# Attention over 32 images: scores accumulated product by product, and the last group transposed by TensorE

### What does this kernel compute?

```python
mean = jnp.mean(x, axis=(0, 2, 3), keepdims=True)
var = jnp.var(x, axis=(0, 2, 3), keepdims=True)
t = (x - mean) * jax.lax.rsqrt(var + EPS)
t = t * gamma[None, :, None, None] + beta[None, :, None, None]
t = t.reshape(B, C, H * W).transpose(0, 2, 1)
q, k, v = jnp.split(t @ W_kqv.T + b_kqv, 3, axis=-1)
attn = jax.nn.softmax(jnp.einsum('bnc,bmc->bnm', q, k) / scale, axis=-1)
o = jnp.einsum('bnm,bmc->bnc', attn, v) @ W_proj.T + b_proj
o = o.transpose(0, 2, 1).reshape(B, C, H, W)
return o + x
```

### What was edited?

Scores: the three products of a tile are issued each over both halves of 512 keys, where before each half got its three products in turn. Last group (63): its four tiles are no longer transposed blockwise and moved by DMA; TensorE transposes them into PSUM (32 transposes of 128x128), ScalarE rounds each tile out of PSUM, VectorE computes the rest, and the values are multiplied in two halves of 256 queries, each with 24 matmuls. VectorE scales and adds the residual by halves, and the last store is split in two, of which the second holds the last group. Head: 15 warm-up matmuls instead of 12, and the partial aggregation of the statistics happens two VectorE images and one ScalarE image earlier. Cut are declarations, and the other places where the last group is taken out of the usual path.

```diff
@@ -34,8 +34,12 @@
 PREVIOUS_LOW = 0
+LAST_TILES, LAST_SLOT = (0, 1, 3, 2), (PAIRS * PAIR_GROUPS - 1) % RING
+LAST_TURNS, LAST_HIGHS, LAST_LOWS = {16: 0, 17: 1, 18: 3, 20: 2}, {17: 0, 18: 1, 19: 3, 21: 2}, {18: 0, 19: 1, 20: 3, 22: 2}
+LAST_SUMS, LAST_READ, LAST_VALUES = 16, 20, 24
+HALVES = 2
 SMALL = 8
-WARM_UP = 12
+WARM_UP = 15
 PROBS = 2
@@ -46,7 +50,7 @@
 DVE_BATCHES = BATCHES - ACT_BATCHES
-LATE_DVE, LATE_ACT = 2, 1
+LATE_DVE, LATE_ACT = 4, 2
 EARLY_DVE, EARLY_ACT = DVE_BATCHES - LATE_DVE, ACT_BATCHES - LATE_ACT
...
@@ -151,7 +167,8 @@
         scores = [psum(f"scores{k}", [P, TOKENS]) for k in range(2)]
-        projected = [psum(f"projected{k}", [P, BANK]) for k in range(2)]
+        projections = psum("projected", [P, 2 * BANK])
+        projected = [projections[:, k * BANK:(k + 1) * BANK] for k in range(2)]
         value_sums = [psum(f"value_sums{k}", [P, BANK]) for k in range(2)]
...
@@ -308,12 +337,15 @@
                 pair_moves(pair, pair, last=pair == PAIRS - 1)
-            moves(PAIRS * PAIR_GROUPS - 1, 1, (PAIRS * PAIR_GROUPS - 1) % RING)
-            for parity in range(2):
-                store(PAIRS - 1, parity)
-
-            for parity in range(2):
-                sp.wait_ge(out_stored[parity], 16 * PAIRS)
+            store(PAIRS - 1, 0)
+            for half in range(BANKS):
+                sp.wait_ge(out_ready, (PAIRS - 1) * PAIR_GROUPS + GROUPS + half + 1)
+                at = x_slot(PAIRS - 1, 1) + half * BANK
+                sp.dma_start(out_v[:, BATCHES - 1, half * BANK:(half + 1) * BANK], x_in[:, at:at + BANK],
+                             ).then_inc(out_stored[1], 16)
+
+            sp.wait_ge(out_stored[0], 16 * PAIRS)
+            sp.wait_ge(out_stored[1], 16 * (PAIRS + 1))
...
@@ -407,11 +439,12 @@
                     batch_moments(rnd, k)
-                    if rnd == STAT_ROUNDS - 1 and k == ACT_SLOTS[0]:
+                    if rnd == STAT_ROUNDS - 2 and k == ACT_SLOTS[-1]:
                         nc.scalar.mul(batch_stats[:, 0:EARLY_ACT, 1:2],
...
                                       ).then_inc(early_ready, 1)
-            nc.scalar.mul(batch_stats[:, EARLY_ACT + 1, 1:2], neg_means[:, EARLY_ACT:EARLY_ACT + 1], -1.0,
+            nc.scalar.mul(batch_stats[:, EARLY_ACT + 1:, 1:2],
+                          neg_means[:, EARLY_ACT:].rearrange("p (b one) -> p b one", one=1), -1.0,
                           ).then_inc(act_stats_ready, 1)
...
@@ -504,29 +537,50 @@
-            def exponentials(tile, j):
+            def last_high_part(n):
+
+                act.wait_ge(last_turned, LAST_TILES.index(n) + 1)
+                act.wait_ge(highs_used, PAIRS * PAIR_GROUPS - 2)
+                act.wait_ge(pt_low_ready, (PAIRS * PAIR_GROUPS - 2) * BLOCKS)
+                nc.scalar.copy(pt_high[:, last_buf, n].rearrange("p m i -> p (m i)"), last_banks[n][:, :]).then_inc(last_high, 1)
+
+            def read_last_inverses():
+
+                g = PAIR_GROUPS - 1
+                act.wait_ge(inv_written[g % 2], 16 * PAIRS * 2)
+                act.dma_start(last_rows, inverses[g, 0:GROUP].rearrange("t a i -> (t a i)").partition_broadcast(P),
+                              ).then_inc(last_spread, 16)
+
+            def exponentials(tile, j, last=False):
                 act.wait_ge(max_ready, tile + 1)
-                after(act, turned_ready, tile - 1)
+                g, t = divmod(j, GROUP)
+                if not (last and g == PAIR_GROUPS - 1 and t >= PROBS):
+                    after(act, turned_ready, tile - 1)
                 s = j % SMALL
-                nc.scalar.activation(probs[:, j % PROBS, :], scores[j % 2][:, :], ACT.Exp, bias=neg_max[:, s:s + 1],
+                prob = last_probs[t] if last and g == PAIR_GROUPS - 1 else probs[:, j % PROBS, :]
+                nc.scalar.activation(prob, scores[j % 2][:, :], ACT.Exp, bias=neg_max[:, s:s + 1],
                                      scale=1.0, accum_out=row_sum[:, s:s + 1]).then_inc(exp_ready, 1)
...
                 for a in range(BLOCKS):
-                    event = lagged(pair, j, SLAB_LAG + a)
+                    event = lagged_slab(pair, j, SLAB_LAG + a)
                     if event:
...
                     write_inverses(event[0] * PAIR_GROUPS + event[1], event[1])
-                event = lagged(pair, j, READ_INVERSES_LAG)
+                event = lagged_slab(pair, j, READ_INVERSES_LAG)
                 if event:
...
                     lagged_act_moves(pair, phase, j)
+                    if j in LAST_HIGHS:
+                        last_high_part(LAST_HIGHS[j])
+                    if j == LAST_READ:
+                        read_last_inverses()
                     return
@@ -535,7 +589,7 @@
                         proj_high_part(batch + (parity + 1), Y0, 1 - parity)
-                exponentials(pair * PAIR + j, j)
+                exponentials(pair * PAIR + j, j, last)
                 lagged_act_moves(pair, phase, j)
@@ -641,10 +695,39 @@
                 if t == GROUP - 1:
-                    if isinstance(pair, int) and pair == 0 and g == 0:
-                        dve.wait_ge(inv_zeroed, 1)
-                    sums = (j - t) % SMALL
-                    nc.vector.reciprocal(inv_cols[:, 0:GROUP], row_sum[:, sums:sums + GROUP]).then_inc(inv_ready, 1)
+                    invert_sums(pair, j)
+
+            def invert_sums(pair, j):
+
+                if isinstance(pair, int) and pair == 0 and j < GROUP:
+                    dve.wait_ge(inv_zeroed, 1)
+                sums = j // GROUP * GROUP % SMALL
+                nc.vector.reciprocal(inv_cols[:, 0:GROUP], row_sum[:, sums:sums + GROUP]).then_inc(inv_ready, 1)
+
+            def last_low_part(n):
+
+                dve.wait_ge(last_high, LAST_TILES.index(n) + 1)
+                nc.vector.tensor_tensor(pt_low[:, LAST_SLOT, n].rearrange("p m i -> p (m i)"), last_banks[n][:, :],
+                                        pt_high[:, last_buf, n].rearrange("p m i -> p (m i)").bitcast(F32),
+                                        ALU.subtract).then_inc(last_low, 1)
+
+            def last_output(half):
+
+                s = slice(half * (BANK // HALVES), (half + 1) * (BANK // HALVES))
+                sums = last_sum_banks[half][:, 0:BANK // HALVES]
+                dve.wait_ge(last_sums, half + 1)
+                if half == 0:
+                    dve.wait_ge(last_spread, 16)
+                nc.vector.tensor_tensor(sums, sums, last_rows[:, s], ALU.mult).then_inc(last_scaled, 1)
+                dve.wait_ge(last_scaled, half + 1)
+                at = x_slot(PAIRS - 1, 1) + BANK
+                for t in range(half * (GROUP // HALVES), (half + 1) * (GROUP // HALVES)):
+                    o = by_tile(x_in[:, at:at + BANK])[:, t]
+                    column = t % (GROUP // HALVES) * P
+                    tile = sums[:, column:column + P].rearrange("p (a i) -> p a i", a=BLOCKS)
+                    done = nc.vector.scalar_tensor_tensor(out=o, in0=tile, scalar=out_bias[:, :], in1=o, op0=ALU.add, op1=ALU.add)
+                if half == HALVES - 1:
+                    done.then_inc(out_ready, 1)
@@ -669,19 +752,24 @@
                     row_max(pair * PAIR + j, j)
+                if last and j == LAST_SUMS:
+                    dve.wait_ge(exp_ready, PAIRS * PAIR)
+                    invert_sums(pair, PAIR - 1)
                 event = lagged(pair, j, TURN_INVERSES_LAG)
...
                     turn_inverses(event[0] * PAIR_GROUPS + event[1], event[1], event[0])
-                event = lagged(pair, j, OUT_LAG - 1)
+                event = lagged_slab(pair, j, OUT_LAG - 1)
                 if event:
...
                 if j > 0:
-                    if j <= PAIR:
+                    if j <= (PAIR - GROUP if last else PAIR):
                         turn_blocks(pair, j - 1)
...
                     output(event[0] * PAIR_GROUPS + event[1], event[1], event[0])
+                if last and j in LAST_LOWS:
+                    last_low_part(LAST_LOWS[j])
                 if r == PREVIOUS_LOW and j <= PAIR and not (first and j == 0):
...
@@ -791,14 +881,14 @@
                     pe.wait_ge(proj_low, nth_chunk(batch, (Y0, Y1)[r // GROUP]) + 1)
-                for h in range(BANKS):
-                    if r == 0:
-                        pe.wait_ge(u_low_ready, batch * BANKS + h + 1)
-                    s = slice(h * BANK, (h + 1) * BANK)
-                    o = scores[j % 2][:, s]
-                    nc.tensor.matmul(o, y_high[:, buf, rows], u_high[:, buf, s], start=True, stop=False)
-                    nc.tensor.matmul(o, y_high[:, buf, rows], u_low[:, buf, s], start=False, stop=False)
-                    done = nc.tensor.matmul(o, y_low[:, buf, rows], u_high[:, buf, s], start=False, stop=True)
+                products = ((y_high, u_high), (y_high, u_low), (y_low, u_high))
+                for n, (y, ukeys) in enumerate(products):
+                    for h in range(BANKS):
+                        if r == 0 and n == 0:
```

(58 more changed lines are left out.)

### What did one profiled run look like?

One profiled execution on the slowest core, in us unless ns is written; L12 is line 12 of the kernel. 1 busy time (PEld: TensorE's weight loads), 2 busy tenths in 40 slices (PEclk: granted clock), 3 DMA queues, 4 the chain that ended last, 5 costly groups with the idle time before them and its releaser, 6 DMA issues.

```text
span 881.0 us, 14493 instructions
## 1 busy us (share of the span) xinstructions
PE 817.6 (93%) x3817; PEld 679.2 (77%) x3817; DVE 797.9 (91%) x962; ACT 713.0 (81%) x1040; POOL 690.3 (78%) x329
## 2 busy tenths in 40 slices
PE   1087999999999999999999999999999999999995
PEld 1065888888888888888888888888888787888883
DVE  5789999999999999999999999999999988999981
ACT  3578888898888888898888888988888878888861
POOL 0016888898888888888888888988888887888984
PEclk9999999999999999999999999999999999999998
DMA  9908799998989899988899989899998887899794
GB/s 365 407 4 203 192 229 234 241 234 230 229 222 244 231 229 237 240 231 221 235 230 235 227 235 241 230 227 235 236 230 227 233 227 194 243 237 225 199 233 132
DMA packets 80671, 201.17 MB, mean 228 GB/s; under 512 B 27365, under 2 KB 27882, under 8 KB 80618
## 3 DMA queue, kind: packets, MB, share of 16 engines
q1 hardware_dynamic: 43968, 132.17, 52.9%
q10 hardware_dynamic: 36650, 68.45, 33.1%
HBM read 48.50 MB, written 17.83 MB: 75 GB/s over the span
## 4 chain that ended last, share of the span: by engine, by line
PE 87%; DMA 4%; DVE 3%; ACT 2%; issue 1%; SPq 1%; ACTq 0%; DVEq 0%
PE value_sums L823 38%; PE scores L799 13%; PE scores L800 13%; PE scores L801 13%; PE projected L779 6%; DMA turned<-in_x 3%; PE projected L772 2%; PE projected L774 2%; PE projected L773 2%; SPq L262 1%; DMA pt_low<-turned 1%; DVE neg_max L628 1%; ACT probs L512 1%; DVE turned L640 1%; DVE stats L562 0%
## 5 line engine op out<-in xcount | busy, mean ns | idle before, releaser
L341 POOL TENSOR_TENSOR pt_low<-pt_low,pt_high 128x1024 fp32r<-128x1024 f32 x256 | 614.2, 2408 | 119.6 <-ACT pt_high L476 118.4
L476 ACT CAST pt_high<-pt_low 128x1024 fp32r<-128x1024 f32 x256 | 267.7, 1046 | 92.9 <-DMA pt_low<-turned 77.2
L628 DVE TENSOR_REDUCE neg_max<-scores 128x1 f32<-128x1024 f32 x256 | 309.2, 1208 | 24.6 <-PE scores L801 24.4
L640 DVE STREAM_TRANSPOSE turned<-probs 128x1024 f32<-128x1024 f32 x256 | 313.1, 1223 | 1.0 <-ACT probs L512 1.0
L512 ACT ACTIVATE probs<-scores,neg_max 128x1024 f32<-128x1024 f32 x256 | 285.2, 1114 | 33.6 <-DVE neg_max L628 33.3
L799 PE MATMUL scores<-u_high,y_high 128*128 128x512 f32 x512 | 206.7, 404 | 7.9 <-ACT probs L512 7.3
L800 PE MATMUL scores<-u_low,y_high 128*128 128x512 f32 x512 | 200.4, 391 | 0.0
L801 PE MATMUL scores<-u_high,y_low 128*128 128x512 f32 x512 | 200.1, 391 | 0.0
L823 PE MATMUL value_sums<-pt_high,v_high 128*128 128x512 f32 x512 | 138.7, 394 | 8.8 <-ACT pt_high L476 6.7
L823 PE MATMUL value_sums<-pt_high,v_low 128*128 128x512 f32 x512 | 136.9, 390 | 0.0
L823 PE MATMUL value_sums<-pt_low,v_high 128*128 128x512 f32 x512 | 136.5, 389 | 0.0
(11 more groups left out here) (95 smaller groups left out, 521.6 us busy)
## 6 DMA issues: line engine op xcount, KB each, us to landing
pt_low<-turned SPq DMA_DIRECT2D x640, 128.0 KB, 3.7
pt_low<-turned ACTq DMA_DIRECT2D x384, 128.0 KB, 3.8
x_in<-in_x SPq DMA_DIRECT2D x32, 512.0 KB, 5.5
inv_rows<-inverses ACTq DMA_DIRECT2D x64, 256.0 KB, 3.5
out_dram<-x_in SPq DMA_DIRECT2D x32, 512.0 KB, 3.9
turned<-in_x SPq DMA_DIRECT2D x28, 512.0 KB, 7.6
inverses<-inv_blocks ACTq DMA_DIRECT2D x64, 16.0 KB
w_in<-in_w_kqv ACTq DMA_DIRECT2D x1, 192.0 KB
```

Source lines behind the costliest of these rows:

```text
L341: nc.gpsimd.tensor_tensor(slab(pt_low[:, slot, a]), raw_slab(slot, a), slab(pt_high[:, buf, a]).bitcast(F32), ALU.subtract).then_inc(pt_lo ...
L476: nc.scalar.copy(pt_high[:, buf, a].rearrange("p m i -> p (m i)"), raw_slab(slot, a)).then_inc(pt_high_ready, 1)
L628: nc.vector.tensor_reduce(neg_max[:, j % SMALL:j % SMALL + 1], scores[j % 2][:, :], axis=AX.X, op=ALU.max, negate=True).then_inc(max_ready, 1)
L640: nc.vector.transpose(turned[:, buf, :, :, t, :].rearrange("p q m i -> p m q i"), probs[:, j % PROBS, :].rearrange("p (m q j) -> p m q j", ...
```

### What were the times without the change?

| what | value |
| --- | --- |
| three runs, median (lowest to highest) | 885.28 us (881.39 to 886.19) |
| the profiled execution's own time | 882.88 us |
| its span | 881.0 us |
| TensorE busy | 817.6 us, 93% |
| VectorE, ScalarE, GpSimd busy | 797.9, 713.0, 690.3 us |
| TensorE's share of the chain that ended last | 87% |
| granted clock, mean; in 860 to 870 us; in 870 to 881 us | 0.994; 0.82; 0.81 |

### Faster or slower?

New time over old: 0.9921, so faster.

The changed kernel takes 877.63 us, median of six runs (874.67 to 878.56), against 884.31 us (881.39 to 886.19) for the kernel before, run beside it: a ratio of 0.9921, 95% interval 0.9897 to 0.9945, or 6.7 us less. The forecast was 880.7 us in 877.0 to 884.8.

The account below looks back on a forecast made before the run. The prediction took TensorE to be always busy in the steady part, so only the ends could gain: 3.8 us in the tail plus 0.8 in the head, 4.6 off 885.28, giving 880.7 us, range 877.0 to 884.8.

Parts of the forecast that it names:

- The order of the products: Steady part: permuting six score products of equal shape was to give no cheaper instruction, 0 us.
- The tail: End of the kernel: without transfers for the last group, the span was to end near 877.2, 3.8 us sooner.
- the transposes: Last group on TensorE: 32 transposes priced as f32 passes of 128 columns, 0.13 us each, 4.2 us.
- The first of them: Last group: the first transpose was to wait about 1.5 us for the last v_low from VectorE.
- What follows the last matmul: End of the span: VectorE's last half about 1.2 us, then the store 3.1 us.
- The 48 short matmuls: Last group: 48 value matmuls of 256 columns at about 0.125 us each, 6.0 us.
- The 48 long ones: TensorE's queue in the tail: 48 matmuls of groups 61 and 62 at 0.226 us each, 10.9 us.
- The clock should hold: Tail: the clock was to hold because the 6 us wait ahead of the last value group is gone.
- The rival: Tail: two-pass transposes (4.2 us more), PSUM copies idling TensorE, lower clock; no tail gain, 886 us; same 0.44, slower 0.04.
- The head: Kernel start: longer warm-up may bring full clock sooner; with earlier partial aggregation, a guessed 0.8 us off.

### Why was the prediction right, and where its terms were off?

The main cause is that the last group no longer waits for transfers: with only the new last group the kernel took 878.32 us against 883.52, a ratio of 0.9942 (0.9922 to 0.9962), 5.2 of the 6.7 us. The measured 877.63 us lies in the range near its lower end; the forecast gain of 4.6 us was two thirds of the measured one.

- **The order of the products was forecast at 0 us.** Right: with only the order changed the ratio was 0.9998 (0.9978 to 1.0018), and a score matmul starts 227 ns after the one before it with either order. That two equal weights already stood side by side at no gain in the old profile was the right thing to read.
- **The tail was forecast at 3.8 us.** The mechanism was right, the size too small: 5.7 us in the profile. The forecast length from group 61 to the end was 27.0 us, the measured one 25.2 (the terms as written add up to an end at 877.1 us, not 877.2). The term most clearly mis-sized is the transposes. They were priced from a row of eight passes of the value projections, 1.05/8 = 0.13 us. But 1.05 us is the row's length with the end of its last matmul, which overlaps the next; the next matmul started at 847.35, 0.81 us after the row's 846.54, so a pass cost 0.101 us. A tile of eight transposes took 856.71 - 855.92 = 0.79 us, or 0.099 each, 3.2 us for 4.2 in all. With each transpose issued twice, the tail grew by 3.5 us, so they lie on the path in full. The first of them waited 0.97 us, not 1.5. What follows the last matmul took 3.6 us for a forecast 4.3: the store that ends the kernel took 2.5 us for a forecast 3.1, which had been read from the store of a whole image, and it now carries half of one. The 48 short matmuls were right: 5.95 us for 6.0. The 48 long ones had been priced from start to start, 0.226 us each, as their rows of eight show again (1.81 us), but with the changes between them and the transposes they took 11.5 us for 10.9, which hides 0.6 us of the other errors.
- **The clock should hold.** Right, and worth about 2 us. Before, the granted clock was 0.70 over the last value group, that is in part at the lower of the two levels (1.2 in place of 2.4 GHz), after TensorE had waited 6.1 us. With that wait filled with useless matmuls the group took 5.75 us in place of 8.0, and the kernel 2.4 us less (ratio 0.9968, 0.9944 to 0.9991). So 2 of the 5.7 us of the tail are the clock. The Trainium skill, "TensorE: Matmul & The Clock Gate", Part 1, calls throttled the default state from which activity releases the engine; the trace agrees, 0.70 after the wait and 1.00 without it.
- **The rival was two passes per transpose and an idle TensorE, with 886 us.** A transpose was one instruction of 0.099 us, and from the first transpose at 853.63 to the last output work at 872.72 us TensorE was busy 19.05 of 19.09 us at clock 1.00. It did not come about.
- **The head was guessed at 0.8 us, by the clock.** This step failed as a mechanism, though its number was harmless. The first exponential did start 0.88 us sooner, but kernels with 12 warm-up matmuls also reached it at 54.2 to 54.5 us in three of five profiles. The clock from 50 to 56 us was low (0.72) in two of these five and in none of the five with 15; whether three more matmuls prevent that is open. The lead did not last either: with only the head changed it was 0.15 us at tile 128. What the three matmuls did otherwise was elsewhere: where the program leaves the loop over pairs, at about 700 us, TensorE had stood still for 2.0 to 3.2 us in the middle of a value quarter in all four profiled kernels with 12 alone, and in none of the six with three more, even when the three were issued at 20 us, ahead of 22.5 us in which TensorE was idle. With 15 warm-up matmuls alone the ratio was 0.9983 (0.9968 to 0.9997), 1.3 us. With the three early it was 0.9986 (0.9968 to 1.0004). Part of what the wait had cost comes back about 30 us later: TensorE then waits 1.8 to 2.4 us for an exponential, and in five of the six kernels the clock fell behind it, to a mean of 0.72 to 0.83 from 729 to 735 us.

Thus 5.2 us from the last group and about 1.3 us from the additional matmuls make 6.5 of the 6.7 us; both have intervals of 1 to 2 us to each side. Why that place stands still was not tried. The profile calls it "issue", and nothing was written to wait for. It depends on how many instructions lie ahead. And DMA queue q8, marked "instruction", moved two packets between 696 and 705 us in each of the four kernels that stood still and one in each of the other six; in the four, TensorE went on 2.7 to 2.9 us after the first of the two had started. This points to the loading of the program as the cause; no run changed the loading, so it is argued, not shown. The stretch from the first tile to the loop's exit was 2 us slower in the changed kernel's profile than before (tile 0 to 208 in 646.9 for 644.9 us). Over the ten profiles it goes with the head: 644.9 to 645.6 us in the five kernels with 12 matmuls in the warm-up, the one with three early ones among them, and 646.1 to 648.9 us in the five with 15. So what the longer warm-up wins ahead of the first tile is lost again on the way. Why is open, and one profile of each kernel is little to go by.

### What carries over to other kernels?

At the end of a pipeline, where nothing more arrives to cover a transfer, replace movement by DMA with work on the engine that would otherwise wait, even if that engine sets the pace elsewhere; here 3.2 us of transposes bought off 6.1 us of waiting and 2 us of low clock. Price such a wait twice, once as idle time and once as the slower matmuls after it. When a part that is edited is far from where the time changes, compare the traces at loop ends, and the granted clock behind each wait, before a story is made of the part.

### What was not expected of the hardware?

- A TensorE transpose of 128x128 f32 is one instruction and costs 0.099 to 0.106 us in the stream, while the f32 projection of that size was two instructions of 0.101 us each.
- The Trainium skill, "TensorE: Matmul & The Clock Gate", Part 4, says that the full clock "doesn't engage" for transpose-mode. In the kernel with each transpose issued twice, TensorE's granted clock was 1.00 from 860 to 868 us, with 16 transposes in every run of them and value matmuls between, so mixed like this they did not lower it; no run here has transposes alone.
- At the exit of this kernel's loop TensorE stood still for 2.0 to 3.2 us in the middle of a run of matmuls, or not at all with three more matmuls 650 to 680 us ahead of it. The price of such a wait depends on the clock behind it: with the clock at 1.00 the eight tiles around it took 29.7 and 30.6 us, with a fall of the clock 31.9 and 33.6 us.
- The warm-up of 12 matmuls took 4.35 to 5.46 us in five kernels with equal warm-ups, and the clock from 50 to 56 us was 0.72 in two of them and 1.00 in three. The Trainium skill, "TensorE: Matmul & The Clock Gate", Part 1, says that the count of slow matmuls varies from run to run; these profiles agree.
